# Experts in groups of 128 rows, repeated weight gathers left out, and an output stage with x loaded six tiles ahead

**Profiler page.** The page is one execution under the profiler, slowest core; times in us unless marked ns, Lnnn a source line. Parts: engine busy times, 40 slices in busy tenths (PEclk is TensorE's granted clock), DMA queues, the critical chain, the costliest instruction groups (busy, mean ns, idle before and its releaser), DMA issues.

```text
span 1482.7 us, 20891 instructions; the slowest of 8 cores (1471.8 to 1482.7 us)
## 1 busy us (share of the span) xinstructions
PE 1297.9 (88%) x7126; PEld 533.2 (36%) x7126; DVE 515.5 (35%) x615; ACT 647.5 (44%) x1172; POOL 331.5 (22%) x349
## 2 busy tenths in 40 slices
PE   2889999889998999999998875564999999999998
PEld 1444444333332333333332332221444444444443
DVE  4454545744443444354533442224012102102101
ACT  1555666467665676766655432223310310310310
POOL 7355350032222322232321021112111101001000
PEclk9999999899999999999999997765999999999999
DMA  9799999075787776679773452222954203204203
GB/s 195 127 128 146 139 135 124 9 194 159 196 160 195 184 209 187 185 201 216 170 199 121 171 184 86 85 85 71 226 128 129 86 29 123 76 29 128 71 29 100
DMA packets 59208, 200.82 MB, mean 135 GB/s; under 512 B 7178, under 2 KB 9282, under 8 KB 55140
## 3 DMA queue, kind: packets, MB, share of 16 engines
q0 software_dynamic: 34448, 119.03, 40.1%
q1 hardware_dynamic: 24276, 80.44, 16.1%
q10 hardware_dynamic: 384, 0.02, 0.0%
HBM read 196.30 MB, written 70.27 MB: 180 GB/s over the span
## 4 chain that ended last, share of the span: by engine, by line
PE 71%; DVE 8%; issue 7%; DMA 6%; ACT 4%; POOL 3%; ACTq 0%; DVEq 0%; SPq 0%; POOLq 0%
PE ps L954 15%; PE ps L972 15%; PE ps L822 11%; PE ps L792 6%; PE ps L771 6%; PE ps L726 6%; PE ps L797 4%; DMA xo<-x 3%; PE ps L779 3%; DVE yd L1486 2%; POOL xo L619 2%; PE ps L720 2%; PE psh L819 1%; DVE xo L1561 1%; DMA xt<-x 1%
## 5 line engine op out<-in xcount | busy, mean ns | idle before, releaser
L1084 ACT ACTIVATE pt<-ps,fb 128x512 bf16<-128x512 f32 (+3 forms) x640 | 360.1, 621 | 193.4 <-PE ps L779 104.7
L822 PE MATMUL ps<-wm,xgt 128*128 128x512 bf16 x736 | 212.5, 391 | 23.3 <-DVE og L1502 19.4
L954 PE MATMUL ps<-yn,w1r 128*128 128x512 bf16 x1024 | 223.7, 381 | 0.0
L972 PE MATMUL ps<-w2r,h 128*128 128x512 bf16 x1024 | 221.7, 379 | 0.0
L1137 ACT ACTIVATE h<-ps 128x512 bf16<-128x512 f32 x128 | 76.4, 597 | 312.2 <-PE ps L954 312.2
L954 PEld LDWEIGHTS ps<-yn,w1r 128*128 128x128 bf16 x1024 | 100.4, 98 | 122.3 <-issue 3.2
L972 PEld LDWEIGHTS ps<-w2r,h 128*128 128x128 bf16 x1024 | 100.2, 98 | 120.8
L1502 DVE COPY og<-ps 128x512 f32<-128x512 f32 x92 | 62.1, 676 | 233.4 <-PE ps L822 233.2
L792 PE MATMUL ps<-pt,vtl 128*64 128x512 bf16 (+3 forms) x640 | 122.2, 378 | 14.6 <-DVE yd L1486 13.5
L1580 DVE SCALAR_TENSOR_TENSOR ro<-gr,wk,ro 128x1024 f32<-128x1024 f32 x32 | 41.1, 1285 | 239.6 <-DMA gr<-ygscr,gix 140.1
L771 PE MATMUL ps<-q,k 64*128 64x512 bf16 (+3 forms) x640 | 117.7, 364 | 6.0 <-DVE vtl L1197 3.4
(11 more groups left out here) (195 smaller groups left out, 1312.3 us busy)
## 6 DMA issues: line engine op xcount, KB each, us to landing
ygscr<-og SPq DMA_DIRECT2D x46, 512.0 KB
wescr<-ew POOLq DMA_DIRECT2D x64, 256.0 KB, 29.2
xt<-x SPq DMA_DIRECT2D x16, 512.0 KB, 15.8
xo<-x SPq DMA_DIRECT2D x16, 512.0 KB, 4.3
accscr<-xo SPq DMA_DIRECT2D x16, 512.0 KB, 2.9
ro<-accscr SPq DMA_DIRECT2D x16, 512.0 KB, 3.3
out<-ro SPq DMA_DIRECT2D x16, 512.0 KB, 3.3
xnscr<-xr SPq DMA_DIRECT2D x16, 256.0 KB, 12.6
```

What stands on the lines that cost most here:

```text
L822: m = e.matmul(pb[6 + i % 2][:, 0:512], XGT[s % 2][:, k * 128:(k + 1) * 128], Wm[s // 2 % 2][:, k * D + hf * 512:k * D + (hf + 1) * 512], ...
L954: i = e.matmul(pb[j % 4][:, 0:512], W1R[k][:, j * 128:(j + 1) * 128], YN16[:, k * T + b * 512:k * T + (b + 1) * 512], start=(k == 0), stop ...
L972: i = e.matmul(pb[4 + (u % 2) * 2 + hf][:, 0:512], H16[hk][:, o * 128:(o + 1) * 128], W2R[hk // 4][:, hk % 4 * D + hf * 512:hk % 4 * D + ( ...
L1084: e.activation(Pt[u % 6][:, q0:512], pb[2 * (n % 2) + j][:, q0:512], AF.Exp, bias=fb[:, h:h + 1]).then_inc(act_exp, 1)
```

**Old kernel.**

| what | us |
|---|---|
| median of 3 executions (1485.49 to 1488.04) | 1487.53 |
| the profiled execution, its time and the span of its slowest core | 1484.32, 1482.7 |
| stretch 300 to 852, attention and experts: length, TensorE busy | 552, 507.9 |
| stretch 852 to 1032, output stage: length, TensorE busy, mean granted clock | 180, 103.6, 0.73 |
| the same stretch: VectorE, ScalarE and GpSimd busy, DMA rate | 56.7, 56.8, 33.2, 103 GB/s |
| stretch 1032 to 1482, MLP: length | 450 |
| expert matmuls, line 822: count, busy | x736, 212.5 |
| first MLP matmuls, line 954: count, busy | x1024, 223.7 |
| landing of a gather of gr, of a load of x into xo, of W1 from its scratch (median) | 4.6, 4.3, 11.6 |

**Computes.**

```python
xn = _layernorm(x, axis=-1)
# attention with a residual, then an MLP with a residual
q, k, v = rms_norm(xn) @ Wq, ... @ Wk, ... @ Wv
y = softmax(normalize(q) @ normalize(k).T + rel_bias[bucket]) @ v
y = y @ Wo + xn
a = relu(rms_norm(y) @ W1) @ W2 + y
# experts on the same xn: 10 logits, top 2, 8 true experts, 2 null ones
weights, selected = top_k(softmax(xn @ gate_w.T + gate_b), 2)
combine_w = normalized weights of the true experts
f = einsum('te,teh->th', combine_w, einsum('td,edh->teh', xn, expert_w) + expert_b)
return x + a + f
```

**Change tried.** A group has 128 rows, so there are 39 groups and 39 slabs at most. A weight index that equals the one two groups earlier has 1024 added; the gather skips indices that are out of bounds. xo has six buffers and yt four; the load of tile t+6 waits only for the reader of tile t. The biases are added to yt in place, and yt is what is stored; x is left out of it, and so is GpSimd's sum. x is loaded again in the last stage, into gr, ahead of the two gathers, and added there. The late loads of W1 and three of W2 stand among the tiles.

```diff
-GR = 256
+GR = 128
 NGR = (2 * T - NTRU) // GR + NTRU
...
-    xo = [at(f"xo{i}", (128, D), F32, (168 + 4 * i) * KB) for i in range(4)]
-    yt = [at(f"yt{i}", (128, D), F32, (184 + 4 * i) * KB) for i in range(2)]
+    xo = [at(f"xo{i}", (128, D), F32, (168, 172, 176, 180, 56, 60)[i] * KB) for i in range(6)]
+    yt = [at(f"yt{i}", (128, D), F32, (184, 188, 152, 156)[i] * KB) for i in range(4)]
...
         for t in range(NTT):
-            e.wait_ge(pool_r, t + 1)
-            e.dma_start(acc_d[t * 128:(t + 1) * 128, :], xo[t % 4][:, :]
+            if t < 4:
+                e.dma_start(W1R[W1_LATE[t]][:, :], w1_d[t, :, :]).then_inc(ld_w1b, 16)
+            if t + 6 < NTT:
+                e.wait_ge(act_xn, t + 1)
+                xo_load(t + 6)
+            elif t < 13:
+                w2_load(t - 10)
+            e.wait_ge(dve_xb, t + 1)
+            e.dma_start(acc_d[t * 128:(t + 1) * 128, :], yt[t % 4][:, :]
                         ).then_inc(st_r[t % 4], 16)
-            if 2 <= t and t + 2 < NTT:
-                e.wait_ge(st_r[(t + 2) % 4], 16 * ((t + 2) // 4))
-                xo_load(t + 2)
...
+                if u >= 1:
+                    e.wait_ge(dve_cb, 3 * u)
+                e.dma_start(gr[:, :], x_d[u * 128:(u + 1) * 128, :]).then_inc(ld_gx, 16)
...
         def wm_load(g):
             if g >= 2:
-                e.wait_ge(pe_m, P_O[2 * g - 3, 1] + 1)
+                e.wait_ge(pe_m, P_O[g - 2, 1] + 1)
             e.indirect_dma_start(Wm[g % 2][:, :], None, we_d[:, :],
-                                 bass.IndirectOffsetOnAxis(ap=wix[:, g:g + 1], axis=0)
+                                 bass.IndirectOffsetOnAxis(ap=wix[:, g:g + 1], axis=0),
+                                 bounds_check=NTRU * 128 - 1, oob_is_err=False
                                  ).then_inc(ld_wm[g % 2], 16)
...
-            if k == "O" and hf == 1 and s % 2 == 1 and s // 2 + 2 < NGR:
-                wm_load(s // 2 + 2)
+            if k == "O" and hf == 1 and s + 2 < NGR:
+                wm_load(s + 2)
...
-        for t in range(NTT):
-            e.wait_ge(dve_yt, t + 1)
-            e.wait_ge(dve_xb, t + 1)
-            e.tensor_tensor(xo[t % 4][:, :], xo[t % 4][:, :], yt[t % 2][:, :], ALU.add
-                            ).then_inc(pool_r, 1)
...
         for i in range(2 * NTT):
-            if i:
-                e.wait_ge(dve_cb, i)
+            e.wait_ge(dve_cb, 3 * (i // 2) + 1 + i % 2)
...
+            TT_(gcm[:, 0:NGR - 2], gsm[:, 66:64 + NGR], gsm[:, 64:62 + NGR], ALU.is_equal
+                ).then_inc(dve_sk, 1)
+            e.wait_ge(dve_g, 52)
+            e.wait_ge(dve_sk, 1)
+            STT(wix[:, 2:NGR], gcm[:, 0:NGR - 2], float(NTRU * 128), wix[:, 2:NGR],
+                ALU.mult, ALU.add).then_inc(dve_sk, 1)
...
-            if t >= 2:
-                e.wait_ge(pool_r, t - 1)
-                e.wait_ge(act_ss, t - 1)
-                e.wait_ge(dve_yn, t - 1)
+            if t >= 4:
+                e.wait_ge(st_r[t % 4], 16 * (t // 4))
...
         def y_biases(t):
             e.wait_ge(pe_b, t + 1)
-            e.wait_ge(act_xn, t + 1)
-            e.wait_ge(ld_xo[t % 4], 16 * (t // 4 + 1))
-            e.tensor_tensor(xo[t % 4][:, :], ps[:, 2048:3072], xo[t % 4][:, :], ALU.add
+            e.wait_ge(act_ss, t + 1)
+            e.wait_ge(dve_yn, t + 1)
+            e.tensor_tensor(yt[t % 4][:, :], ps[:, 2048:3072], yt[t % 4][:, :], ALU.add
                             ).then_inc(dve_xb, 1)
...
         def o_experts(u):
             r = ro[u % 2][:, :]
             e.wait_ge(ld_ro[u % 2], 16 * (u // 2 + 1))
+            e.wait_ge(ld_gx, 16 * (u + 1))
+            e.tensor_tensor(r, gr[:, :], r, ALU.add).then_inc(dve_cb, 1)
             for k in range(2):
                 e.wait_ge(ld_gr, 16 * (2 * u + k + 1))
-                if k:
-                    e.wait_ge(dve_cb, 2 * u + 1)
+                e.wait_ge(dve_cb, 3 * u + 1 + k)
                 e.scalar_tensor_tensor(r, gr[:, :], wk[k][:, u:u + 1], r,
                                        ALU.mult, ALU.add).then_inc(dve_cb, 1)
```

More of the change, by code:

```diff
@@ L255, in build_nc @@
     msk = gt("msk", 128, BF16)
-    gsm = gt("gsm", 96)
+    gsm = gt("gsm", 104)
     iota10 = gt("iota10", 12)
@@ L259, in build_nc @@
     gbB = gt("gbB", 12)
-    jthr = gt("jthr", 8)
-    giota = gt("giota", 24)
+    jthr = gt("jthr", 16)
+    giota = gt("giota", 40)
     tix = gt("tix", NTT)
@@ L329, in build_nc @@
     cv_e, cv_1, cv_2 = sem("cv_e"), sem("cv_1"), sem("cv_2")
-    dve_id, pe_id = sem("dve_id"), sem("pe_id")
+    dve_id, pe_id, dve_sk = sem("dve_id"), sem("pe_id"), sem("dve_sk")
     ld_xg = [sem(f"ld_xg{i}") for i in range(3)]
@@ L338, in build_nc @@
     ld_ln2 = sem("ld_ln2")
-    ld_xo = [sem(f"ld_xo{i}") for i in range(4)]
+    ld_xo = [sem(f"ld_xo{i}") for i in range(6)]
+    ld_gx = sem("ld_gx")
     st_r = [sem(f"st_r{i}") for i in range(4)]
@@ L367, in build_nc @@
     act_ss, act_r2, dve_yn, pe_yt = sem("act_ss"), sem("act_r2"), sem("dve_yn"), sem("pe_yt")
-    act_ev, pool_r = sem("act_ev"), sem("pool_r")
+    act_ev = sem("act_ev")
     pe_h, act_h, pe_o, dve_o = sem("pe_h"), sem("act_h"), sem("pe_o"), sem("dve_o")
@@ L423, in xo_load, with w2_load @@
         def xo_load(t):
-            e.dma_start(xo[t % 4][:, :], x_d[t * 128:(t + 1) * 128, :]
-                        ).then_inc(ld_xo[t % 4], 16)
+            e.dma_start(xo[t % 6][:, :], x_d[t * 128:(t + 1) * 128, :]
+                        ).then_inc(ld_xo[t % 6], 16)
         for i in range(NPC):
             yg_store(i)
-            if i == P_O[NSL - 3, 1]:
+            if i == P_O[NSL - 2, 1]:
                 for t in range(4):
                     xo_load(t)
+        e.wait_ge(pe_pv, NST)
+        xo_load(4)
+        xo_load(5)
+        def w2_load(i):
+            e.dma_start(W2R[i][:, :], w2_d[i, :, :]).then_inc(ld_w2[i], 16)
         e.wait_ge(cv_1, 256)
         e.wait_ge(cv_2, 256)
-        e.wait_ge(pe_qk, NST)
         e.wait_ge(pool_y, 40)
[L438 to L443, removed]
-        for t in range(NTT):
-            e.wait_ge(pool_r, t + 1)
-            e.dma_start(acc_d[t * 128:(t + 1) * 128, :], xo[t % 4][:, :]
-                        ).then_inc(st_r[t % 4], 16)
-            if 2 <= t and t + 2 < NTT:
-                e.wait_ge(st_r[(t + 2) % 4], 16 * ((t + 2) // 4))
-                xo_load(t + 2)
-        for i in range(4):
-            w2_load(i)
+        for t in range(NTT):
+            if t < 4:
[7 more added lines that the diff above has]
+            e.dma_start(acc_d[t * 128:(t + 1) * 128, :], yt[t % 4][:, :]
+                        ).then_inc(st_r[t % 4], 16)
+        w2_load(3)
         e.wait_ge(dve_yn, NTT)
@@ L500, in pool_prog @@
                ).then_inc(pool_set, 1)
-        e.iota(jthr[:, :], [[GR, 8]], channel_multiplier=0, **low).then_inc(pool_set, 1)
+        e.iota(jthr[:, :], [[GR, 16]], channel_multiplier=0, **low).then_inc(pool_set, 1)
         e.iota(giota[:, 0:NGR], [[1, NGR]], channel_multiplier=0, **low).then_inc(pool_set, 1)
@@ L567, in pool_prog @@
         e.wait_ge(dve_w, 7)
+        e.wait_ge(dve_sk, 2)
         wm_load(0)
@@ L614, in pool_prog @@
         y_mul(e, 31)
-        for t in range(NTT):
-            e.wait_ge(dve_yt, t + 1)
-            e.wait_ge(dve_xb, t + 1)
-            e.tensor_tensor(xo[t % 4][:, :], xo[t % 4][:, :], yt[t % 2][:, :], ALU.add
-                            ).then_inc(pool_r, 1)
         e.wait_ge(pe_b, NTT)
-        for i in range(4, 8):
+        for i in (4, 6, 7):
             w2_load(i)
+        e.wait_ge(st_r[2], 64)
+        e.wait_ge(st_r[3], 64)
+        w2_load(5)
         e.wait_ge(st_z, 16)
@@ L815, in part @@
                     e.wait_ge(dve_m, P_T[s] + 1)
-                    e.wait_ge(ld_wm[s // 2 % 2], 16 * (s // 4 + 1))
+                    e.wait_ge(ld_wm[s % 2], 16 * (s // 2 + 1))
             if kind == "T":
@@ L822, in part @@
                 m = e.matmul(pb[6 + i % 2][:, 0:512], XGT[s % 2][:, k * 128:(k + 1) * 128],
-                             Wm[s // 2 % 2][:, k * D + hf * 512:k * D + (hf + 1) * 512],
+                             Wm[s % 2][:, k * D + hf * 512:k * D + (hf + 1) * 512],
                              start=(k == 0), stop=(k == 7))
@@ L1088, in y_xn @@
         def y_xn(t):
-            e.wait_ge(ld_xo[t % 4], 16 * (t // 4 + 1))
+            e.wait_ge(ld_xo[t % 6], 16 * (t // 6 + 1))
             if t >= 2:
                 e.wait_ge(dve_yt, t - 1)
-            e.activation(xnb[t % 2][:, :], xo[t % 4][:, :], AF.Identity,
+            e.activation(xnb[t % 2][:, :], xo[t % 6][:, :], AF.Identity,
                          bias=nmr[:, t:t + 1], scale=rstd[:, t:t + 1]).then_inc(act_xn, 1)
@@ L1099, in y_norm @@
                 e.wait_ge(dve_yn, t - 1)
-            e.activation(junk[:, :], yt[p][:, :], AF.Square, accum_out=r2c[:, p:p + 1]
+            e.activation(junk[:, :], yt[t % 4][:, :], AF.Square, accum_out=r2c[:, p:p + 1]
                          ).then_inc(act_ss, 1)
```

(28 more changed lines are left out.)

**Effect.** Run time went down by 8.5%.

| | before | after |
|---|---|---|
| median | 1487.78 us (4 executions) | 1360.26 us (4 executions, 1359.84 to 1364.01) |
| ratio, 95% interval | | 0.9151 (0.9132 to 0.917) |
| profiled execution, span of its slowest core | 1484.32, 1482.7 | 1364.01, 1362.5 |
| core 3, start to the first product with Wo | 851.9 | 823.8 (-28.1) |
| from there to the first product with W1 | 180.6 | 80.1 (-100.5) |

The three stretches add up to the 120.2 us that the span of core 3 lost. The medians differ by 127.5 us: the profiled execution of the changed kernel was its slowest of four, 3.8 us over the median, and that of the kernel before lay 3.5 under its own. The Wo products start 17 to 53 us earlier over the eight cores, some 35 in the middle.

What follows compares the result with a forecast made beforehand. The load of x was taken to bound the output stage before, TensorE after; TensorE was busy for 92% of attention and experts. 1487.5 - 87 - 30 + 4 + 7 = 1381 us, range 1360 to 1408.

Steps and rivals of the forecast that it cites:

- the wait on x: Output stage: in a tile of 12.9 us, the wait that ends last is the load of x.
- The size of that stage: Output stage: TensorE bounds it at about 5 us a tile, 93 us for 180, minus 87.
- start, end and the DMA queue: Output stage: start, end and late W1 loads sharing the queue with x and stores add some 13 us.
- The clock: Output stage: the clock, 0.73 before the change, should rise as the gaps close; no separate size given.
- GpSimd's sum: Output stage: part of the loop over the load of x that the change takes apart; no separate size given.
- Seven slabs fewer, minus 30 plus 4: Attention and experts: fewer matmuls and transposes save 30 us; short waits at changes of expert add 4.
- The strongest way to the other side: Changes of expert: gathers queue behind weight casts, TensorE waits 11.7 us at some 14 loads, 1541 us; chance of slower 0.02.
- The end, plus 7: Last two tiles of the last block: three turns of gr per tile bring the chain out behind TensorE, plus 7 us.
- the step from the store to the load: Output stage: the load of x starts only when GpSimd's sum has been stored; no separate size given.

**Why the prediction was right, and which of its terms were off.**

The forecast was 1381 us, from 1360 to 1408; the kernel took 1360.26 us against 1487.78. That is 0.3 us inside the range, and one of the four executions lay outside it with 1359.84, so that it was partly luck that the range held.

**The main cause** of the 127.5 us is the output stage, and in it the load of x. Before, x of tile t+2 was loaded only after GpSimd's sum of tile t, because the load stood behind the store of that sum in SyncE's queue, and ScalarE and VectorE finished tile t+1 only after they had taken up tile t+2. This round of sum, load (4.0 to 4.6 us), ScalarE, VectorE and sum took 12.9 us a tile, while TensorE needs 4.5. With x loaded four tiles ahead into six buffers, and the rest of the stage as before, the tile took 6.29 us and the kernel 1406.05 in place of 1489.09 us, in one execution. The whole change of the output stage, without the experts' part, took 1394.93 us, a ratio of 0.937 (0.9338 to 0.9402). I had said from the trace before that the wait on x set the pace, and it did. I had also said that the load starts only when the sum has been stored, and that was misread: the load was issued 0.4 us after the issue of the store, and SyncE waited for the sum (154.2 us in 14 waits) and never for a store. No term of the forecast depends on it.

**The size of that stage** is the term that missed: I put 93 us in place of 180 for it, and it took 80.1 on the slowest core, from the first product with Wo to the first with W1. Two readings went wrong. I added the printed durations, 3.63 us for the Wo product and 1.2 for transposes and biases, and rounded to 5 us a tile; but successive matmul groups overlap at their ends by what the profile prints, and the distance from start to start was 4.54 us: 7 us over 16 tiles. And I gave 13 us to start, end and the DMA queue, where 80.1 - 16 * 4.54 = 7.5 is left: with 294 GB/s moved in this stage, VectorE waited for a store only twice, 3.2 us in all.

**The clock** rose as I had said it should, once the gaps close. Before, TensorE stood still for 5 to 8 us in a tile, and a product of 16 matmuls took 4.9 to 6.3 us, with a mean granted clock of 0.73 over the stage; after, the gaps are gone, the clock is 0.98 and the product takes 3.63 in most tiles. TensorE's busy time in the stage fell from 104.2 to 74.0 us with the same instructions. No separate gain is to be booked for this: before, the round through the load of x set the time, and no work of TensorE stands in it.

**GpSimd's sum** I had put down as part of the same loop without a price of its own. With x loaded ahead and the sum kept, it was the next limit at once: the next tile's y (yt, in two buffers) waits for it, 38.3 us in 14 waits, and the tile is 6.29 us. Taking it away and giving yt more buffers is worth the last 20 us of the stage; what each of the two is worth was not measured. The sum takes 2.34 us for 1024 columns. The Trainium skill, GPSIMD Engine Reference, section 3.1 (side-by-side cycle accounting), gives about 2.6 cycles of 1.2 GHz for an element of such a sum with two inputs, an estimate of 2.2 us; the trace agrees.

**Seven slabs fewer, minus 30 plus 4**: I had put minus 30 us for TensorE's work on seven slabs of expert rows and plus 4 for short waits for an expert's weights, and the mechanism held. With the groups of 128 rows alone, and the output stage as before, the ratio was 0.9808 (0.9781 to 0.9834), minus 28.6 us, against the 26 forecast. TensorE's busy time in this stretch fell by 28.0 us on core 3 (507.3 to 479.3, from 302 us to the first Wo product) and its idle time stayed at 42.5. The short waits came at about their price: 6.7 us in three waits on the slowest core, 0.7 to 6.7 over the cores. The other cores, less held up, started the output stage some 35 us earlier; since the slowest of eight counts, part of that is not in the time.

**The strongest way to the other side**, 1541 us with TensorE standing for a whole landing of 11.7 us at some 14 changes of expert, did not come: there were three waits, 6.7 us together. Even with all 39 gathers made to bring their 2 MB the kernel took 1388 us, 28 more than the change. There TensorE waited 22.5 us in ten places, 7.2 us at the longest against a landing of 13.0 in the middle, since a gather has the slab ahead of it, some 13 us, to hide behind. So it is leaving the repeats out that makes the smaller groups pay: they bring 29 to 35 us with it, and without it a difference within the intervals.

**The end, plus 7**: on core 3 the stretch from the first W1 product was 8.4 us longer, and without the second load of x and its sum the kernel took 1353.66 us, 6.6 less. I had said that a third turn of the one buffer gr, with the load of x, lengthens the chain of the last tile beyond TensorE's time. It does: VectorE ended the last tiles 8.2 us behind TensorE, and without the third turn its last sum waited for TensorE again.

So the terms held in sign, and the mechanism in all but the step from the store to the load. Of the 21 us of error the larger part is the 13 of the output stage; the rest lies in the attention stretch, where 26 were forecast and the runs with and without the small groups differ by 29 to 35 us, and in the spread of the cores.

**What to carry to other kernels.**

Where a load stands in a queue behind a store that waits for a tile's last operation, look for the loop that closes through both, and read in the queue's own waits whether it is the operation or the store that holds the load. When the busiest engine's own work for a tile is a third of the tile's period, a longer lead of the loads can be worth more than all else: here about 83 of 127.5 us. Ask at once which loop stands next: here it was a sum on GpSimd, 2.34 us where VectorE takes 1.22 for one of the same size, and the tile's period was half of what it had been. Price a saturated TensorE by the distance of starts, not by the sum of printed durations. And when work is moved out of a stage into the last one, follow it through to the last tile: one more load with 1.2 us of work in a single-buffered chain came out as 7 us at the end.

**What the runs showed of the hardware.**

- A gather in which every index is out of bounds still costs. It lands after 2.2 us at least, its semaphore rises as usual, and GpSimd takes its 1.06 us to issue it. The changed kernel and the one with whole gathers move the same 62248 packets, but 10410 of them in place of 7466 are under 512 bytes: the 2944 more are 23 gathers of 128 rows, so a row left out is still a packet, only a small one.
- The clock fell behind a short wait of TensorE. The windows of core 3 around its first wait for weights in the changed kernel:

```profile
442.00:446.00 4.00, 1.30 (x12) 0.41 (x12) 3.52 (x2) 2.28 (x4) 1.83 (x2) 1.00 1.00 264
446.00:450.00 4.00, 4.00 (x17) 0.77 (x17) 1.60 (x2) 1.31 (x3) 1.81 (x2) 0.57 0.83 231
450.00:460.00 10.00, 10.00 (x67) 3.42 (x65) 2.08 (x3) 7.55 (x13) 1.95 (x2) 1.00 0.35 78
```

  TensorE was busy for 1.30 of 4 us, and the clock granted over the next 4 us was 0.57 on average, between its levels of 2.4 and 1.2 GHz; then it was full again. The one wait in the first window was for the weights, 2.7 us. That it caused the drop was not tested by itself.
- At full clock 256 matmuls of 512 columns take 55.25 us (the distance of the MLP's blocks), 215.8 ns each. The Trainium skill, TensorE: Matmul & The Clock Gate, Part 1, section "Wait — 56ns, not 53.3ns?", gives 215.7 ns from start to start; the trace agrees, while the page's rows print 379 to 381 ns for the mean of one.
